# Reordering the slots of a windowed-attention stage, and taking input statistics two tiles ahead

**Profile.** How to read it: one execution, slowest core, us unless ns; L and a number is a source line. 1 busy time by engine, 2 the same in 40 slices (tenths; PEclk the granted TensorE clock), 3 DMA queues, 4 the chain that set the end, 5 groups by cost and what they waited for, 6 DMA issues and landing times.

```text
span 1794.0 us, 26788 instructions; the slowest of 8 cores (1787.4 to 1794.0 us)
## 1 busy us (share of the span) xinstructions
PE 1610.9 (90%) x9106; PEld 730.3 (41%) x9106; DVE 1068.7 (60%) x1545; ACT 867.1 (48%) x1256; POOL 107.9 (6%) x191
## 2 busy tenths in 40 slices
PE   2787889999998989999976679999999999999997
PEld 1443444443443434444433234444444444444443
DVE  3667561245564647464647666667676767675766
ACT  1454544655554545454533035655455555545442
POOL 3102000000000000000000000011001011000000
PEclk9798899999999999999989799999999999999999
DMA  9996336212132324131339565122112122032333
GB/s 146 174 191 120 97 119 140 58 50 51 42 93 61 89 65 98 56 97 34 97 60 152 136 134 99 30 59 56 34 36 60 30 60 54 6 124 89 106 106 129
DMA packets 100563, 154.18 MB, mean 86 GB/s; under 512 B 46816, under 2 KB 58512, under 8 KB 97232
## 3 DMA queue, kind: packets, MB, share of 16 engines
q0 software_dynamic: 34096, 63.85, 19.8%
q1 hardware_dynamic: 66336, 88.62, 16.9%
HBM read 123.91 MB, written 52.43 MB: 98 GB/s over the span
## 4 chain that ended last, share of the span: by engine, by line
PE 65%; DVE 14%; DVEq 6%; DMA 5%; issue 5%; ACT 3%; POOL 1%; SPq 1%; ACTq 0%; POOLq 0%
PE ps L553 17%; PE ps L375 11%; PE ps L578 7%; PE ps L477 6%; PE ps L294 4%; PE ps L583 4%; PE ps L467 3%; DMA AR<-x_in 3%; PE ps L387 3%; PE ps L416 2%; PE ps L425 2%; DVE WA L854 2%; DMA AR<-scT 2%; DVEq L976 2%; PE ps L453 2%
## 5 line engine op out<-in xcount | busy, mean ns | idle before, releaser
L375 PE MATMUL ps<-XT,WA 128*128 128x512 bf16 x1024 | 244.0, 384 | 0.0
L699 ACT ACTIVATE AR<-ps 128x1024 bf16<-128x1024 f32 (+2 forms) x192 | 186.1, 970 | 103.6 <-PE ps L387 101.6
L553 PE MATMUL ps<-WA,WB 128*128 128x512 bf16 x1024 | 226.9, 382 | 8.4 <-ACT AR L767 6.2
L783 ACT ACTIVATE AR<-AR,LNB,LNG 128x512 bf16<-128x512 bf16 x192 | 145.7, 806 | 163.8 <-DVE AR L1055 163.6
L767 ACT ACTIVATE AR<-ps,CB 128x512 bf16<-128x512 f32 x192 | 128.7, 683 | 141.0 <-PE ps L553 140.6
L1044 DVE TENSOR_TENSOR AR<-AR 128x512 bf16<-128x512 bf16 x192 | 81.3, 425 | 190.9 <-ACT AR L767 188.8
L553 PEld LDWEIGHTS ps<-WA,WB 128*128 128x128 bf16 x1024 | 100.4, 98 | 130.4 <-issue 13.1
L908 DVE TENSOR_TENSOR AR<-AR,MLOC 128x3072 bf16<-128x3072 bf16 x48 | 84.4, 1758 | 115.2 <-ACT AR L699 115.2
L477 PE MATMUL ps<-WA,XT 128*128 128x512 bf16 x512 | 125.1, 405 | 23.4 <-DVE AR L951 23.4
L467 PE MATMUL ps<-WA,AR 128*128 128x512 bf16 x512 | 127.1, 396 | 17.2 <-DVE AR L951 16.3
L375 PEld LDWEIGHTS ps<-XT,WA 128*128 128x128 bf16 x1024 | 91.6, 98 | 122.6 <-issue 29.8
(11 more groups left out here) (140 smaller groups left out, 2074.4 us busy)
## 6 DMA issues: line engine op xcount, KB each, us to landing
AR<-scT POOLq DMA_DIRECT2D x48, 512.0 KB, 7.8
AR<-x_in POOLq DMA_DIRECT2D x64, 256.0 KB, 6.7
y<-AR SPq DMA_DIRECT2D x32, 512.0 KB, 3.1
xnT<-XT SPq DMA_DIRECT2D x8, 1024.0 KB, 8.6
remT<-AR SPq DMA_DIRECT2D x8, 1024.0 KB, 8.0
XT<-xnT SPq DMA_DIRECT2D x8, 1024.0 KB, 5.8
AR<-remT SPq DMA_DIRECT2D x64, 128.0 KB, 3.6
x<-AR SPq DMA_DIRECT2D x32, 256.0 KB, 2.6
```

The costliest lines, as they stand in the source:

```text
L375: mm = t.matmul(u.ap, w(c, p * 128, 128), xt(j % 2, c), start=(c == 0), stop=(c == 7))
L553: mm = t.matmul(u.ap, wmat(2 * k3, c, oc * 128, 128), rt(tt, c), start=(c == 0), stop=(c == 7))
L699: s.activation(dst[:, :, col + lo:col + hi], src[:, :, lo:hi], AF.Exp, scale=ISQ).then_inc(u.drained)
L783: s.activation(yb, yb, AF.Gelu, bias=LNB[:, 8 * i + c:8 * i + c + 1], scale=LNG[:, 8 * i + c:8 * i + c + 1]).then_inc(g_done)
```

**Timings so far.**

| what | value |
|---|---|
| time, median of three runs | 1799.08 us |
| the profiled execution: its own time | 1795.51 us |
| its span on the slowest core (core 1) | 1794.0 us |
| spans of the 8 cores | 1787.4 to 1794.0 us |
| TensorE matmul busy | 1610.9 us (90%) |
| VectorE busy | 1068.7 us (60%) |
| ScalarE busy | 867.1 us (48%) |
| chain that ended last, by engine | PE 65%, DVE 14%, DVEq 6%, DMA 5%, issue 5%, ACT 3% |
| matmul busy in 0 to 200, 400 to 600, 800 to 1000, 1200 to 1400 us | 136.67, 189.72, 162.40, 195.36 us |
| granted clock in the same four stretches | 0.87, 0.97, 0.92, 1.00 |

**Task.**

```python
h = layernorm(x)                       # x: 16 sequences x 2048 tokens x 1024
Q, K, V = h @ wq, h @ wk, h @ wv       # 16 heads of 64
local = window_attention(Q, K, V)      # blocks of 256 queries, window of 256 keys
GQ = h @ wgq                           # 8 latent heads of 64
GK, GV = pool32(h @ wgk), pool32(h @ wgv)       # mean over 32 tokens: 64 latents
rem = softmax(mask(GQ @ GK.T / 8)) @ GV @ r_out_w
out = (sigmoid(Q . gl) * local + sigmoid(Q . gr) * rem) @ w_out
x = x + out
h = layernorm(x)
for blk in range(3):                   # weights: 4-bit codes times scales, plus low-rank lora
    y = h @ W[2*blk].T + bias
    y = gelu(layernorm(y))
    h = (y @ W[2*blk+1].T + bias) + h
x = x + h
```

**Change tried.** On TensorE, each slot of the windowed attention now begins with the lora product (in two of 8 slots), then projects keys and queries, broadcasts the factors, projects the output, and computes scores a and b, attends, and computes scores c. Before, the key projection stood between scores a and b, and the lora product, query projection and output projection stood after scores c. ScalarE and VectorE follow the new order. VectorE masks pair g at the start of slot g and no longer in slot g-1, does `resid` for pair p in slot p and no longer in slot p+1, and runs `factor_a` after the last `resid` of the tile. In the latent stage the statistics of tile j+2 are taken between the mask and the factors of tile j; before, those of tile j+1 were taken at the start of tile j. The feed-forward is not touched.

```diff
@@ TensorE, slot p of tile j
+                    if p in (1, 5):
+                        lora(2 * j + p // 4)
+                    if j + 1 < NJ:
+                        project("k", wk, j + 1, p)
+                        project("q", wq, j + 1, p)
                     if j >= 1:
                         bcast(g - 8)
+                    if j >= 2:
+                        wout(j - 2, p)
                     if g + 1 < 8 * NJ:
                         scores_a(g + 1)
-                    if j + 1 < NJ:
-                        project("k", wk, j + 1, p)
-                    if g + 1 < 8 * NJ:
                         scores_b(g + 1)
...
                     attend(g)
                     if g + 1 < 8 * NJ:
                         scores_c(g + 1)
-                    if p in (1, 5):
-                        lora(2 * j + p // 4)
-                    if j + 1 < NJ:
-                        project("q", wq, j + 1, p)
-                    if j >= 2:
-                        wout(j - 2, p)
@@ ScalarE, slot p of tile j
+                    if p % 2 == 0 and 4 * (j - 2) + p // 2 - 1 >= 0:
+                        rstd_a(4 * (j - 2) + p // 2 - 1)
+                    if j + 1 < NJ:
+                        k_evac(j + 1, p)
+                        evac(junit["q", j + 1, p], ("q", j + 1, p), a(A_Q + p * 512, 512))
+                    if p == 2:
+                        centre(2 * j)
                     if g + 1 < 8 * NJ:
                         exp_a(g + 1)
-                    if j + 1 < NJ:
-                        k_evac(j + 1, p)
-                    if g + 1 < 8 * NJ:
                         exp_b(g + 1)
...
@@ VectorE, latent stage
             pool_l(0)
+            stats_l(1)
             for j in range(NJ):
-                if j + 1 < NJ:
-                    stats_l(j + 1)
                 if j >= 1:
                     normed_l(j - 1)
...
                 mask_l(j)
+                if j + 2 < NJ:
+                    stats_l(j + 2)
                 factor_l(j)
@@ VectorE, windowed attention
-            mask_a(0)
             for j in range(NJ):
                 for p in range(8):
                     g = 8 * j + p
+                    mask_a(g)
+                    if p in (1, 5):
+                        dequant_w(2 * j + p // 4)
+                    if p % 2 == 0 and 4 * (j - 2) + p // 2 - 1 >= 0:
+                        norm_a(4 * (j - 2) + p // 2 - 1)
                     if j >= 1:
                         mix(g - 8)
-                    if j >= 2 and p >= 1:
-                        resid(j - 2, p - 1)
-                    if p in (1, 5):
+                    if j >= 2:
+                        resid(j - 2, p)
+                    if p == 7:
+                        factor_a(j)
+                    if p in (0, 4):
                         dequant_t(2 * j + p // 4)
-                    if g + 1 < 8 * NJ:
-                        mask_a(g + 1)
-                    if p % 2 == 0 and 4 * (j - 2) + p // 2 - 1 >= 0:
-                        norm_a(4 * (j - 2) + p // 2 - 1)
-                    if p in (1, 5):
-                        dequant_w(2 * j + p // 4)
-                factor_a(j)
-                if j >= 2:
-                    resid(j - 2, 7)
```

More of the change, by code:

```diff
@@ L742, in act @@
                     g = 8 * j + p
+                    if p % 2 == 0 and 4 * (j - 2) + p // 2 - 1 >= 0:
[5 more added lines that the diff above has]
+                        centre(2 * j)
                     if g + 1 < 8 * NJ:
                         exp_a(g + 1)
-                    if j + 1 < NJ:
-                        k_evac(j + 1, p)
-                    if g + 1 < 8 * NJ:
                         exp_b(g + 1)
-                    if p % 2 == 0 and 4 * (j - 2) + p // 2 - 1 >= 0:
-                        rstd_a(4 * (j - 2) + p // 2 - 1)
                     if j >= 1:
@@ L756, in act @@
                         exp_p(g + 1, S0, "sc", 1024, 0)
-                    if p == 2:
-                        centre(2 * j)
-                    if j + 1 < NJ:
-                        evac(junit["q", j + 1, p], ("q", j + 1, p), a(A_Q + p * 512, 512))
             def y1_evac(sn, oc):
@@ L1020, in dve @@
                     g = 8 * j + p
+                    mask_a(g)
[3 more added lines that the diff above has]
+                        norm_a(4 * (j - 2) + p // 2 - 1)
                     if j >= 1:
                         mix(g - 8)
-                    if j >= 2 and p >= 1:
-                        resid(j - 2, p - 1)
-                    if p in (1, 5):
-                        dequant_t(2 * j + p // 4)
-                    if g + 1 < 8 * NJ:
-                        mask_a(g + 1)
-                    if p % 2 == 0 and 4 * (j - 2) + p // 2 - 1 >= 0:
-                        norm_a(4 * (j - 2) + p // 2 - 1)
-                    if p in (1, 5):
-                        dequant_w(2 * j + p // 4)
-                factor_a(j)
-                if j >= 2:
-                    resid(j - 2, 7)
+                    if j >= 2:
[3 more added lines that the diff above has]
+                    if p in (0, 4):
+                        dequant_t(2 * j + p // 4)
             def square(sn, c):
```

**Outcome.** The kernel now needs 3.3% less time.

The kernel after the change takes 0.9667 of the time before (95% interval 0.9633 to 0.9702). Applied to 1798.9 us, the median of the kernel before in the same series of runs, that is 1739 us, about 60 us less. The profiled execution took 1733.84 us with a span of 1732.3 us, against 1795.51 and 1794.0 us. In some executions of either kernel the cores of one die run at a lower clock; the comparisons leave these out, and where a profile fell into one, a core of the other die is read, with its number given.

A forecast was written before the change was run, and what follows sets the result against it. TensorE was taken to bound both changed stages, losing time to PSUM units VectorE drains late. Terms 22 + 23 + 15 + 4 + 5 - 8 = 61 us gave 1738 us; predicted 1740 us, range 1712 to 1770 us.

The forecast's parts named there:

- The latent stage: Latent tiles: TensorE's waits for the multiplication (20.8 us) and normalisation (5.9 us) go, less 5 us; net gain 22 us.
- the wait for the pooled means: Latent stage: this 9.6 us wait stays or grows, since TensorE reaches it earlier; 5 us taken off the gain.
- The wait of the values phase: Windowed attention: five waits for the last residual add, behind the factors, go; 23.4 us, plus 15 us of slow matmuls.
- the clock's recovery: Windowed attention: matmuls after each values-phase wait run slowly, costing 3.0 us each time, 15 us in five.
- The output projection at the end of the stage: End of windowed attention: the same inversion holds it up 16.3 us; only 4 us counted as gain.
- Fewer switches between tile shapes: Windowed attention on TensorE: fewer switches between tile shapes may give 5 us.
- The broadcast behind mask and dequantisation: Windowed attention: the broadcast now waits behind mask and dequantisation in two slots of a tile, an estimated 8 us loss.
- the scores' waits for the mixing: Windowed attention: the 13.1 us of waits for the mixing stay, with tiles 1 and 7 running at latency.
- The other side: Tiles 2 to 6: the moved mask costs 1.5 us in each of 40 slots; 60 us return, about 1798 us.

**Why the prediction was right, and where it was off.**

The prediction was 1740 us, from a sum of 61 us in six terms; the kernel after takes about 1739 us, 60 us less. The total was right, and so was the mechanism, but not all of the terms: the largest miss, nearly 10 us too little in the latent stage, was cancelled by three terms that came out less favourable than predicted. That the total came out within 2 us is in part luck.

**The main cause.** VectorE works through its instructions in order, and in two places it made TensorE wait because longer work stood ahead of what TensorE needed. With only the input statistics moved behind the latent mask the kernel took 0.9827 of the time before. With only the last residual add of each tile moved ahead of the softmax factors it took 0.9797. With these two moves and the slots in their old order it took 0.9619 (0.9592 to 0.9647), no more than the whole change at 0.9667 (0.9633 to 0.9702). With the factors put back ahead of the add in the changed kernel it took 0.9889: 40 us came back. The Trainium skill ("PSUM — Partial Sum Buffer", "Engine vs sequencer instructions") says that the queues of VectorE and ScalarE are strict first-in first-out; these runs agree, since exchanging two calls was worth 36 us.

**The latent stage: predicted gain 22 us, measured 31.8 us.** This was the mis-sized term. The prediction added up waits: 20.8 us for the multiplication, 5.9 us for the normalisation, less 5 us that would come back in the wait for the pooled means. The first two went as predicted; the wait for the pooled means grew by 2.8 us and small new waits for ScalarE added 7.6 us. Over five tiles TensorE's idle time did fall by 16.9 us. But the prediction left out that the matmuls between those waits ran slowly: their busy time fell by another 14.0 us, and the granted clock over these tiles rose from 0.89 to 1.00. A row of before showed it: four matmuls after a wait of 3.28 us took 2.14 us, where the same four took 1.03 us once the wait was gone. With the statistics moved alone the stage ended 31.3 us earlier, so the order of the slots has no part in this. The prediction made this correction for the attention stage and forgot it for the latent stage.

**The wait of the values phase: predicted gain 38 us, measured 35.4 us.** The prediction took 23.4 us of waits and 15 us for the clock's recovery. With the last residual add moved alone the five tiles together took 35.4 us less, and in the one tile read 4.85 us of idle time and 3.1 us of busy time went. The Trainium skill ("TensorE: Matmul & The Clock Gate", "HAM oscillation — how this bites in real kernels") describes a kernel whose wait in each tile sends the clock back down, so that every tile starts slowly. The traces agree for both stages here: the granted clock was 0.89 over five latent tiles and 0.96 in an attention tile with the waits, and 1.00 without them, on eight busy cores. After the wait of 4.85 us in the kernel before, matmuls of 512 columns started 0.43 us apart, where the later ones start 0.22 us apart: the first is the lower level of the clock, 1.2 GHz, the second the full one, 2.4 GHz.

**The output projection at the end of the stage: predicted gain 4 us, measured none.** The prediction read a wait of 9.4 us as the same inversion. It was not: the add that TensorE waited for had itself waited 11.45 us for a load of the input, and the issue of that load had waited for a store. The rows of the kernel before:

```profile
999.90 0.55 POOL L1176 DMA_DIRECT2D AR<-x_in  x1 [20.89 <-DMA x<-AR]
1003.71 0.69 DVE L951 TENSOR_TENSOR AR<-ps,AR 128x512 bf16<-128x512 f32 x1 [11.45 <-DMA AR<-x_in]
...
1004.55 3.57 PE L467 MATMUL ps<-WA,AR 128*128 128x512 bf16 x8 [9.44 <-DVE AR L951]
```

After the change it is the same wait with 13.3 us. The waits view names the last releaser only; the releaser's own wait, one row further back, names the cause. What the inversion did cost, 5.25 us, is still there with 5.50 us, since the next tile's adds still stand behind the factors.

**Fewer switches between tile shapes: predicted gain 5 us, measured 5.7 us, cause not shown.** The five full tiles took 407.9 us with the new order of the slots and 413.6 us with the old one, both with the two moves on VectorE, and on all eight cores. In one of them the same matmuls were busy 77.47 us in place of 79.04 us, at a clock of 1.00 in both. But the 5 us had no row behind them, and no run changes the number of switches alone, so that they came out is luck as far as the runs can tell.

**The broadcast behind mask and dequantisation: predicted loss 8 us, measured about 11 us, and not where it was put.** The prediction expected this in two slots of every tile, and let the scores' waits for the mixing stay at 13.1 us. The broadcast's waits for the dequantisation did grow by 8.1 us, from 9.9 to 18.0 us, but all of it came in tile 7, which lacks the two projections of the next tile: 13.0 us in place of 2.1 us. In tile 1 they fell from 4.2 to 0.8 us, and in tiles 2 to 6 they hardly changed. The waits for the mixing did not stay: they grew to 19.3 us. In tile 7 they fell from 12.9 to 9.6 us, but in tile 1, which lacks the output projection, they went from 0.2 to 9.7 us. There the key projection no longer stands between the first two parts of the scores, and the second part takes the unit that the mixing drains. Part of it came back in tile 1 as a clock of 1.00 in place of 0.96, with 3.6 us less of busy time. In all, tiles 0 and 1 took 3.3 us longer on the slowest core and tile 7 took 7.8 us longer up to the last matmul of the output projection, the longer wait for the input load among them. With the old order in tile 7 alone the kernel took 0.9613 (0.9581 to 0.9644).

So the slot order, most of the diff, brings no gain of its own: it saves 5.7 us in the five full tiles and loses about 11 us in the tiles that lack a part of the work. The traces of all eight cores put the net loss at about 5 us (a median of 674 us against 669 us with the same two moves and the old order, from the gates of tile 0 to the last broadcast). The kernel's times agree, but their intervals meet at the edge (0.9633 to 0.9702 and 0.9592 to 0.9647), so for the whole time this loss is likely and not shown.

**The other side,** that the mask in its new slot makes each of 40 slots 1.5 us longer, did not come: each of the five full tiles had 1.4 us or less of TensorE idle time in all (in one, 81.13 us busy of 82.50 us).

**What to carry to other kernels.**

Look at what stands ahead of an instruction that frees a PSUM unit, on an engine that works in order; moving one call was worth more here than reordering the slots on all three engines. Price a repeated wait by two numbers: the idle time, and the slow matmuls behind it, read from the granted clock and from the same matmuls elsewhere in the trace; take both from a window over several periods. Follow a wait one step further, to what its releaser waited for, before counting it as gained, and check a new order in the first and last tiles, where part of the work that hides the latency is missing.

**What the runs showed of the hardware.**

The clock's loss went neither with the work in the way nor with TensorE's idle time. With half of the statistics moved, the wait of 3.28 us in a latent tile became two of 0.90 and 0.54 us, and 78% of the clock's share of the gain was there with 53% of the idle time's. In the tile read before the change, the waits before the clock fell were 1.56 us and 3.28 us, with the matmuls of the latent keys and values between them. Whether the longest wait or their sum decides, the runs do not tell.

On all eight cores at once, an attention tile of the kernel after ran at a granted clock of 1.00, with TensorE busy 98% of the time on the slowest core (81.13 of 82.50 us).
